# Handovers of a two-layer gated block on eight cores: order of the front's products, halved reductions, fewer dummy products

## The chip, the cores and the metric

The kernel runs on the eight cores of one Trainium2 chip; cores 0 to 3 are one die, 4 to 7 the other. The metric is the device time of the slowest core in microseconds (us); several runs are taken and the median is told. TensorE (PE in the rows) does the matrix products and the transposes, VectorE (DVE) reductions and two-operand arithmetic, ScalarE (ACT) evictions and functions, GpSimd (POOL) element-wise work beside them, SyncE (SP) most of the transfers. The engines run by themselves and meet at semaphores.

## The reference

The input is `x`, eight batches of 256 rows of 256, with a context of the same shape. Four parts are added to `x` in turn, each scaled by the tanh of a gate:

```python
x = x + jnp.tanh(g_xattn[0]) * _L0_xattn_ref(_layernorm(x), ctx, W, b)
x = x + jnp.tanh(g_ffn[0]) * _L0_ffn_ref(_layernorm(x), w_gate, w_up, w_down)
x = x + jnp.tanh(g_xattn[1]) * _L1_xattn_ref(ctx, _layernorm(x), W, b)
x = x + jnp.tanh(g_ffn[1]) * _L1_ffn_ref(_layernorm(x), ...)
```

The first is a product of the normalised rows plus the summed context's product. The second is a gated feed-forward of width 768, in which activations and weights are rounded to a scale that comes from the largest absolute value of the whole tensor: `up = qdq(x @ Wu.T)`, `gate = qdq(x @ Wg.T)`, `gate = qdq(gate * round(sigmoid(gate)))`, `o = qdq(gate * up)`, then `o @ Wd.T`. The third is an attention between the context and the normalised rows. The fourth is a layer of its own: an attention with eight query heads of which a gate picks two for each row, one shared key and value head and a relative-position score, and a feed-forward of sixteen experts of which a second gate picks two.

## The kernel before, in words

The maxima of the second part run over all eight batches. Every core therefore computes the first two parts up to the product `gate * up` for all 2048 rows, and takes from there only its own batch of 256 rows (two tiles of 128). Nothing is exchanged between cores.

Each engine has one instruction list, written out by hand; the order in the list is the order of execution, and semaphores are the only other rule. There is no planner. A wait holds up all that stands behind it on its engine.

*The front.* x comes in four loads of 512 KB. For each of the eight batches TensorE turns two tiles (`a_turn`, L1285), ScalarE copies the turned tiles (L1027), TensorE multiplies them (`a_product`, L1315, eight records of 256 columns), and VectorE takes the product in (`a_product_in`, L579) and signals `a_c0`. The list is turns 0 to 3, products 0, 1, 2, turns 4 and 5 (which need the third load), two short products (L1332), product 3, turns 6 and 7, products 4 and 5, the context's product, 6 and 7, then 16 small products (L1357) that end the front.

*Gate and up.* Products are split: each 32-bit operand is written as a high and a low part, and three products of the parts replace one full product (`split_product`, L1279). ScalarE evicts the results: for the up products `u_out` takes sign (L1149) and absolute value (L1150) of two rows of a bank pair, VectorE reduces the maxima (L744). The Sigmoid's table is loaded ahead of the first up product's eviction (L1141).

*The loop to the maximum.* Six times VectorE rounds the Sigmoid (L755), reduces an up maximum (L744) and multiplies (L761). Then two maxima go through TensorE to be taken over all partitions (`largest(3, 2, 1, 2)`, L1393), VectorE makes two scales (L657, L787, L789) and ScalarE begins to round the product into PSUM in nine units (L1185), with GpSimd rounding the up values beside it (L453) and VectorE multiplying (L796).

*The output.* One more maximum gives the factor `so`. ScalarE rounds the six parts `so_` (L1191), VectorE takes the rounding constant off (L811), TensorE multiplies with the down weights. GpSimd meanwhile splits query weights (L464 to L468) and then takes the powers (`pow_half`, L380) on which VectorE's normalisation waits.

*The tail.* Small attention: scores, exponential on ScalarE (L1202), turns (L1515), a copy of the turned tile on ScalarE (L1205), products (L1554). Then the gate, eight query heads (`m_query`: the first three heads, `SPLIT_Q`, as full products at L1582, the rest split at L1279), masks (L1597, evicted at L1223) with which VectorE picks the rows' heads (L920), the position scores (L1633), which are copied (L1231), written to a scratch tensor and read back with shifted rows (`skew_out`, `skew_in`, on the queues of SyncE and ScalarE), keys, scores (L1640), values (L1644), softmax on VectorE and ScalarE (L949, L1246, L959), turn of the probabilities (L1657), their copy (L1250), attention products (L1663), output products (L1670), and the sixteen experts.

Where TensorE has nothing to do, the list has dummy products (`warm(n, bank)`, L1292, two records each). Weights of the experts are split by ScalarE and GpSimd (`w1h`, `w1l`, L489, L491) and VectorE (`w2_low`, `w1_low`, L935) in their free time.

Of the kernel before, what the change touches and what calls it, by code (L numbers as in the profile page):

```python
# [13 lines left out]
F32 = mybir.dt.float32  # L14
# [42 lines left out]
def gated_block_kernel(nc, a, out):  # L57
    with ExitStack() as ctx:
# [81 lines left out]
        qwl = over("qwl", [P, KD, EA * HD], "xwbuf")  # L140
        qbh = over("qbh", [EA, HD], "xwbuf", 13824); qbl = over("qbl", [EA, HD], "xwbuf", 13952)
# [151 lines left out]
        def skew_in(engine, t):  # L293

            skewed = bass.AP(tensor=a["skew"].tensor, offset=a["skew"].offset + t * P * RELROW + P - 1,
                             ap=[[RELROW - 1, P], [TB * P * RELROW, 2], [1, S]])
            engine.dma_start(B[:, :, t, :], skewed).then_inc(m_rin[t], 16)

        @block.sync
        def _(sp):  # L300
# [44 lines left out]
            sp.wait_ge(u_mm, NCH * KF // 2)  # L345
# [16 lines left out]
        def _(pool):  # L362
# [110 lines left out]
            pool.wait_ge(q_hi, 1)  # L473
# [14 lines left out]
            for k in range(KD):  # L488
# [3 lines left out]
                    .then_inc(e_split, 1)  # L492
            for t in range(TB):
# [15 lines left out]
        def _(dve):  # L509
# [270 lines left out]
            dve.wait_ge(u_red, NCH * KF // 2)  # L780
            dve.wait_ge(g_prod, KF)
            nc.vector.tensor_reduce(pmax[:, 1:2], amx[:, 24:24 + NCH * KF // 2], AX.X, ALU.max)
            nc.vector.tensor_reduce(pmax[:, 2:3], amx[:, 40:40 + KF], AX.X, ALU.max).then_inc(mx_part, 1)
            for i in range(2):
                scale_of(ssp[:, i:i + 1], 3, 2, i * P, scm[:, i:i + 1].to_broadcast([P, P]), 1.0)
            after()
            then(nc.vector.reciprocal(cup[:], ssp[:]))  # L787
            after()
            nc.vector.tensor_tensor(cup[:], cup[:], snum[:], ALU.mult).then_inc(s_up, 1)  # L789
# [3 lines left out]
            for n, (first, last) in enumerate(out_units):  # L793
                dve.wait_ge(p_rnd, n + 1)
# [6 lines left out]
            scale_of(so[:, 0:1], 4, 7, 0, so[:, 2:3].to_broadcast([P, P]), 1.0 / QMAX)  # L801
# [214 lines left out]
        def _(act):  # L1016
# [121 lines left out]
            for m in range(KF):  # L1138
                g_out(3, m)
# [638 lines left out]
```

## Time and profile before

| | us |
|---|---|
| median of 3 runs | 236.14 (235.93 to 238.55) |
| profiled execution | 237.05 |
| span of core 5 in it, the slowest | 235.1 |
| spans of cores 0 to 3 | 233.4, 233.0, 234.0, 231.4 |
| spans of cores 4 to 7 | 234.0, 235.1, 235.0, 232.8 |
| busy on core 5: PE, DVE, ACT, POOL | 208.1, 182.7, 144.3, 120.8 |

The span runs from the first to the last instruction of a core. The profile tells for each engine how long it was busy, and TensorE's busy time contains the dummy products, so its 89% is not a bound by itself. The chain of waits follows the work that ended last back from the end, from each piece to what released it. The timeline lists an engine's groups of instructions with the idle time in front of each and what ended it. A matmul of full 32-bit operands shows as two records, the parts of a split product as one each.

### The profile page before, as it was taken

What the parts mean: (1) busy time and instruction counts of PE and PEld (TensorE: products, weight loads), DVE (VectorE), ACT (ScalarE), POOL (GpSimd) and SP (SyncE); (2) the same over time, 40 slices, a digit from 0 to 9 for tenths busy, and PEclk for the clock granted to TensorE, in tenths of its full rate; (3) what the DMA queues carried; (4) which work ended last, traced back from release to release, by engine and by line L of the source; (5) the groups of instructions that cost most, each with busy time, mean ns of one, the idle gap of its engine ahead of it and who ended that gap; (6) DMA issues with size and microseconds to landing.
All of it is one profiled execution on the core that took longest, in us unless ns stands there. A gap on an engine that the chain in (4) does not pass through costs nothing.

```text
span 235.0 us, 3506 instructions; the slowest of 8 cores (231.4 to 235.1 us)
## 1 busy us (share of the span) xinstructions
PE 208.1 (89%) x1228; PEld 179.7 (76%) x1228; DVE 182.7 (78%) x391; ACT 144.3 (61%) x263; POOL 120.8 (51%) x130
## 2 busy tenths in 40 slices
PE   3788999689799999999998249999999899999994
PEld 3777879568688887888887148777887687899993
DVE  0396999899996846799999699685688869875765
ACT  2036838547599546999999599693254630076460
POOL 5144857700448301999994399272399000564341
PEclk9999997999999999999999858999999999999999
DMA  4997394000000002000004997000000500000001
GB/s 76 293 252 274 94 322 115 3 0 0 0 0 3 1 0 92 0 0 0 0 3 149 328 291 304 0 3 0 1 3 0 156 0 3 0 0 3 1 0 45
DMA packets 7184, 16.54 MB, mean 70 GB/s; under 512 B 2264, under 2 KB 4864, under 8 KB 6656
## 3 DMA queue, kind: packets, MB, share of 16 engines
q1 hardware_dynamic: 6320, 15.86, 21.6%
q10 hardware_dynamic: 848, 0.47, 0.8%
q8 instruction: 9, 0.15, 0.2%
q14 instruction: 7, 0.06, 0.1%
HBM read 15.28 MB, written 1.05 MB: 69 GB/s over the span
## 4 chain that ended last, share of the span: by engine, by line
PE 44%; DVE 21%; ACT 14%; DMA 7%; POOL 5%; issue 5%; SPq 1%; DVEq 0%; ACTq 0%; POOLq 0%
PE ps L1279 19%; DMA x<-in_x 7%; DVE gbuf L761 5%; PE ps L1315 4%; ACT ps L1185 4%; PE ps L1292 3%; DVE amx L744 2%; DVE ubuf L796 2%; DVE sigbuf L755 2%; PE ps L1285 2%; PE ps L1694 2%; ACT gbuf L1077 2%; PE ps L1699 2%; ACT gbuf L1163 2%; PE ps L1695 2%
## 5 line engine op out<-in xcount | busy, mean ns | idle before, releaser
L1292 PE MATMUL ps<-ones,ident 128*128 128x128 f32 x288 | 43.2, 310 | 11.6 <-DVE amx L796 6.6
L1292 PEld LDWEIGHTS ps<-ones,ident 128*128 128x128 f32 x288 | 40.7, 222 | 13.1 <-DVE amx L796 7.2
L1279 PE MATMUL ps<-xqh,wTh 128*128 128x512 f32 x94 | 37.5, 399 | 0.0
L1279 PE MATMUL ps<-xql,wTh 128*128 128x512 f32 x94 | 36.7, 390 | 0.0
L1279 PE MATMUL ps<-xqh,wTl 128*128 128x512 f32 x94 | 36.6, 390 | 0.0
L446 POOL TENSOR_SCALAR gbuf<-gbuf,sg 128x512 f32<-128x512 f32 x20 | 23.4, 1189 | 15.0 <-DVE gbuf L766 15.0
L686 DVE TENSOR_REDUCE amx<-gbuf 128x1 f32<-128x512 f32 x24 | 15.7, 680 | 7.0 <-ACT gbuf L1102 6.9
L1279 PEld LDWEIGHTS ps<-xql,wTh 128*128 128x128 f32 x94 | 17.6, 188 | 3.8
L1279 PEld LDWEIGHTS ps<-xqh,wTl 128*128 128x128 f32 x94 | 17.7, 188 | 3.4
L1279 PEld LDWEIGHTS ps<-xqh,wTh 128*128 128x128 f32 x94 | 17.7, 188 | 3.4
L1011 DVE SCALAR_TENSOR_TENSOR ubuf<-ps,ubuf 128x256 f32<-128x256 f32 x32 | 13.7, 479 | 7.6 <-PE ps L1279 7.6
L380 POOL TENSOR_TENSOR gbuf<-gbuf,neghalf 128x1 f32<-128x1 f32 (+1 forms) x7 | 5.1, 738 | 26.7 <-DVE gbuf L983 20.7
L1102 ACT COPY gbuf<-ps 128x512 f32<-128x512 f32 x24 | 13.8, 589 | 7.1 <-PE ps L1279 7.1
L505 POOL TENSOR_TENSOR hidl<-ubuf,hidh 128x256 fp32r<-128x256 f32 x16 | 10.4, 647 | 13.1 <-ACT ubuf L1267 12.9
L453 POOL TENSOR_SCALAR ubuf<-ubuf,cup 128x1536 f32<-128x1536 f32 (+2 forms) x9 | 12.4, 1404 | 7.2 <-DVE cup L789 7.2
L796 DVE CUSTOM_DVE_ANT_0 ubuf<-ps,ubuf 128x1536 f32<-128x1536 int16 (+2 forms) x9 | 14.0, 1578 | 1.7 <-ACT ps L1185 1.6
L1315 PE MATMUL ps<-gbuf,ubuf 128*128 128x256 f32 x64 | 14.8, 384 | 0.4 <-DVE gbuf L567 0.4
L744 DVE TENSOR_REDUCE amx<-ubuf 128x1 f32<-128x1024 f32 x12 | 14.5, 1206 | 0.6 <-ACT ubuf L1150 0.6
L761 DVE CUSTOM_DVE_ANT_0 gbuf<-gbuf,sigbuf 128x2048 f32<-128x2048 f32 x6 | 14.4, 2402 | 0.6 <-ACT gbuf L1163 0.6
L1185 ACT ACTIVATE ps<-gbuf,magic,cup 128x1536 f32<-128x1536 f32 (+2 forms) x9 | 13.2, 1488 | 1.9 <-DVE cup L789 1.2
L394 POOL TENSOR_TENSOR ubuf<-ubuf,winv 128x1536 f32<-128x1536 f32 x2 | 5.6, 2783 | 16.4 <-DVE winv L527 16.4
L1315 PEld LDWEIGHTS ps<-gbuf,ubuf 128*128 128x128 f32 x64 | 11.8, 190 | 2.5 <-DVE gbuf L567 0.6
(319 smaller groups left out, 541.2 us busy)
## 6 DMA issues: line engine op xcount, KB each, us to landing
xwbuf<-in_L_ffn_ff_w SPq DMA_DIRECT2D x2, 2048.0 KB, 18.4
x<-in_x SPq DMA_DIRECT2D x4, 512.0 KB, 14.1
ubuf<-in_ctxT SPq DMA_DIRECT2D x2, 1024.0 KB, 18.3
xwbuf<-in_L_ffn_q_w SPq DMA_DIRECT2D x1, 1024.0 KB, 6.6
xwbuf<-in_L_ffn_o_w SPq DMA_DIRECT2D x1, 1024.0 KB, 10.1
gbuf<-in_L_ffn_w_gate SPq DMA_DIRECT2D x1, 768.0 KB, 20.7
ubuf<-in_L_ffn_w_up SPq DMA_DIRECT2D x1, 768.0 KB, 4.7
ubuf<-in_L_ffn_w_down SPq DMA_DIRECT2D x1, 768.0 KB, 6.3
```

The source lines that it names most:

```text
L446: nc.gpsimd.tensor_scalar(piece, piece, sg[:, 1:2], MAGIC, ALU.mult, ALU.add).then_inc(g_rnd, 1)
L453: nc.gpsimd.tensor_scalar(ubuf[:, first:last], ubuf[:, first:last], cup[:, 0:1], MAGIC, ALU.mult, ALU.add)\
L686: nc.vector.tensor_reduce(amx[:, n:n + 1], g[:, m, CH * j:CH * j + CH], AX.X, ALU.max, apply_absolute_value=True)\
L744: nc.vector.tensor_reduce(amx[:, 24 + n:25 + n], u[:, 2 * h:2 * h + 2, CH * j:CH * j + CH], AX.XY, ALU.max)\
L761: nc.vector.tensor_tensor_reduce(g[:, m, :], g[:, m, :], low16(sig[:, m % 2, :], U16), 1.0, 0.0, ALU.mult, ALU.max, amx[:, 40 + m:41 + m]) ...
L796: nc.vector.tensor_tensor_reduce(ubuf[:, first:last], low_half(product_rounded(n), I16), low_half(ubuf[:, first:last], I16), 1.0, 0.0, ALU ...
L1011: ins = nc.vector.scalar_tensor_tensor(acc[:, t, :], expert_out(e, t), nG[:, t, e:e + 1], acc[:, t, :], ALU.mult, ALU.add)
L1102: nc.scalar.copy(g[:, m, CH * j:CH * j + CH], bank(2 + n % 6)).then_inc(g_ev, 1)
L1185: nc.scalar.activation(product_rounded(n), gbuf[:, first:last], ACT.Identity, scale=cup[:, 1:2], bias=magic[:])\
L1279: ins = mm(out_, w[w_], v[v_], start=start and n == 0, stop=stop and n == 2, skip_group_check=True)
L1292: mm(ps[:, bank_, 0:P], ident[:], ones[:], start=True, stop=True, skip_group_check=True)
L1315: ins = mm(bank2(2 + b % 3)[:, t, :], xT[:, k, c0:c0 + P], w0s[:, k, :], start=(k == 0), stop=(k == KD - 1), skip_group_check=True)
```

## The change: what it does

- Front: product 1 waits for VectorE's intake of product 0 (`a_c0`), and product 2 moves behind turns 4 and 5.
- Up products: the first one is signalled and evicted row by row (`first_unit`), so SyncE's wait counts one more; the Sigmoid's table is loaded six evictions earlier.
- Scales: the up maximum is reduced and sent through TensorE before the last product, the product's maximum after it; two scale steps instead of one joint; GpSimd starts at the first. VectorE rounds the first of the nine units, ScalarE the other eight.
- Output: `so` is signalled one step earlier, VectorE rounds the first of the six parts; GpSimd takes the attention's two powers before the bias remainder.
- Small attention: VectorE copies the first turned tile; one dummy product between the two turns instead of two behind them.
- Queries: all heads are split products; ScalarE makes the first three heads' high parts (`qwh_first`), VectorE the low parts; the first two heads begin with the products that don't need the low part of the rows (`first_queries`); the first selection moves into the gate's steps.
- Position scores: they start one mask earlier and before the keys' first product; values come before scores; 192 of 256 columns are read back and GpSimd fills the rest with zeros; ScalarE issues its read before two weight copies; one remainder (`w1_low(0)`) moves from VectorE to GpSimd, one (`w2_low(2)`) behind the values.
- Softmax: 20 dummy products become 6, 2, 2 and 1 with waits between them and 1 behind the first turn; the attention products of each tile follow their turn, the second tile's after the first group of output products.

```diff
+            first = t * (S - RELW)
+            skewed = bass.AP(tensor=a["skew"].tensor, offset=a["skew"].offset + t * P * RELROW + P - 1 + first,
+                             ap=[[RELROW - 1, P], [TB * P * RELROW, 2], [1, RELW]])
+            engine.dma_start(B[:, :, t, first:first + RELW], skewed).then_inc(m_rin[t], 16)
...
-            sp.wait_ge(u_mm, NCH * KF // 2)
+            sp.wait_ge(u_mm, NCH * KF // 2 + 1)
...
+            for t in range(TB):
+                pow_half(rs2[:, 0, t:t + 1], ve2[:, 0, t:t + 1], c_var, t + 1, tail_rstd)
             nc.gpsimd.tensor_tensor(qbl[:], qb[:], qbh[:].bitcast(F32), ALU.subtract).then_inc(q_lo, 1)
             for t in range(TB):
-                pow_half(rs2[:, 0, t:t + 1], ve2[:, 0, t:t + 1], c_var, t + 1, tail_rstd)
-            for t in range(TB):
                 pow_half(rs2[:, 1, t:t + 1], ve2[:, 1, t:t + 1], m_var, t + 1, tail_rstd)
...
+            for t in range(TB):
+                outside = slice(RELW, S) if t == 0 else slice(0, S - RELW)
+                nc.gpsimd.memset(B[:, :, t, outside], 0.0).then_inc(e_split, 1)
+            pool.wait_ge(e_hi, EF // 4 + 1)
+            nc.gpsimd.tensor_tensor(w1l[:, 0, SECOND_HALF], w1[:, 0, SECOND_HALF], w1h[:, 0, SECOND_HALF].bitcast(F32), ALU.subtract)\
+                .then_inc(e_low, 1)
...
+                if not units:
+                    dve.wait_ge(u_red, NCH * KF // 2)
+                    nc.vector.tensor_reduce(pmax[:, 1:2], amx[:, 24:24 + NCH * KF // 2], AX.X, ALU.max).then_inc(mx_part, 1)
...
+            def scale_and_factor(i, k):
+                scale_of(ssp[:, i:i + 1], k, (2, 6)[i], i * P, scm[:, i:i + 1].to_broadcast([P, P]), 1.0)
+                after()
+                then(nc.vector.reciprocal(cup[:, i:i + 1], ssp[:, i:i + 1]))
+                after()
+                nc.vector.tensor_tensor(cup[:, i:i + 1], cup[:, i:i + 1], snum[:, i:i + 1], ALU.mult).then_inc(s_up, 1)
...
+            scale_and_factor(0, 3)
+            scale_and_factor(1, 4)
+            dve.wait_ge(s_up, 2)
+            dve.wait_ge(kw_ready, 2)
+            first, last = out_units[0]
+            nc.vector.tensor_scalar(product_rounded(0), gbuf[:, first:last], cup[:, 1:2], MAGIC, ALU.mult, ALU.add).then_inc(w_deq0, 1)
...
-            then(nc.vector.tensor_tensor(so[:, 1:2], so[:, 1:2], so[:, 2:3], ALU.mult))
-            after()
+            nc.vector.tensor_tensor(so[:, 1:2], so[:, 1:2], so[:, 2:3], ALU.mult).then_inc(s_o, 1)
+            dve.wait_ge(s_o, 1)
             dve.wait_ge(o_own, 2)
-            nc.vector.tensor_tensor(so[:, 3:4], so[:, 0:1], tg[:, 2:3], ALU.mult).then_inc(s_o, 1)
-            for m in range(KF):
-                dve.wait_ge(o_rnd, m + 1)
+            then(nc.vector.tensor_scalar(so_[:, 0], so_[:, 0], so[:, 1:2], MAGIC, ALU.mult, ALU.add))
+            after()
+            nc.vector.tensor_scalar(oq[:, 0], so_[:, 0], -MAGIC, None, ALU.add).then_inc(o_q, 1)
+            for m in range(1, KF):
+                dve.wait_ge(o_rnd, m)
                 nc.vector.tensor_scalar(oq[:, m], so_[:, m], -MAGIC, None, ALU.add).then_inc(o_q, 1)
...
+                if t == 0:
+                    dve.wait_ge(c_pturn, 1)
+                    nc.vector.tensor_copy(pxT[:, :, 0:P], ps[:, 6, 0:S].rearrange("p (k q) -> p k q", k=TB)).then_inc(kv_ready, 1)
+            dve.wait_ge(q_hi, 1)
+            nc.vector.tensor_tensor(qwl[:, :, 0:SPLIT_Q * HD], qw[:, :, 0:SPLIT_Q * HD], qwh_first[:].bitcast(F32), ALU.subtract)\
+                .then_inc(m_rel, 1)
...
+                if first_query:
+                    dve.wait_ge(m_qmm, 1)
+                    nc.vector.tensor_copy(qsel, query(0).unsqueeze(1).to_broadcast([P, 2, S])).then_inc(m_qsel, 1)
...
-            w2_low(2)
-            w1_low(0)
             dve.wait_ge(m_kvmm, 2)
             nc.vector.tensor_tensor(val, ps[:, 0, 0:2 * HD].rearrange("p (k h) -> p k h", k=2),
                                     vb[:].unsqueeze(1).to_broadcast([P, 2, HD]), ALU.add).then_inc(m_v, 1)
+            w2_low(2)
             for t in range(TB):
                 dve.wait_ge(m_smm, t + 1)
+                dve.wait_ge(e_split, 2 * KD + t + 1)
...
+            def first_unit():
+                for i in range(2):
+                    act.wait_ge(u_mm, i + 1)
+                    nc.scalar.activation(sgnu[:, i, :], ps[:, 2 + i, 0:S], ACT.Sign)
+                    ins = nc.scalar.activation(u[:, i, 0:CH], bank(2 + i), ACT.Abs)
+                ins.then_inc(u_ev, 1)
             def u_out(j, h):
                 n = 3 * j + h
-                act.wait_ge(u_mm, n + 1)
+                if n == 0:
+                    return first_unit()
+                act.wait_ge(u_mm, n + 2)
...
             act.wait_ge(s_o, 1)
-            for m in range(KF):
+            act.wait_ge(o_own, 2)
+            for m in range(1, KF):
...
+            act.wait_ge(ld_qo, 32)
+            nc.scalar.copy(qwh_first[:], qw[:, :, 0:SPLIT_Q * HD]).then_inc(q_hi, 1)
             for t in range(TB):
                 act.wait_ge(c_nmax, t + 1)
                 nc.scalar.activation(px[:, t, :], px[:, t, :], ACT.Exp, bias=cnm[:, t:t + 1], accum_out=cz[:, t:t + 1]).then_inc(c_exp, 1)
-            for t in range(TB):
-                act.wait_ge(c_pturn, t + 1)
-                nc.scalar.copy(pxT[:, :, t * P:(t + 1) * P], ps[:, 6 + t, 0:S].rearrange("p (k q) -> p k q", k=TB)).then_inc(c_pT, 1)
+            act.wait_ge(c_pturn, TB)
+            nc.scalar.copy(pxT[:, :, P:2 * P], ps[:, 7, 0:S].rearrange("p (k q) -> p k q", k=TB)).then_inc(c_pT, 1)
...
+            act.wait_ge(m_rout[1], 16)
+            skew_in(act, 1)
             for k in range(KD):
                 nc.scalar.copy(w1h[:, k, SECOND_HALF], w1[:, k, SECOND_HALF]).then_inc(e_hi, 1)
-                if k == 0:
-                    act.wait_ge(m_rout[1], 16)
-                    skew_in(act, 1)
...
             a_product(0)
+            pe.wait_ge(a_c0, 1)
             a_product(1)
-            a_product(2)
             a_turn(4)
             a_turn(5)
+            a_product(2)
...
-            warm(5, 2)
-            largest(3, 2, 1, 2)
+            warm(3, 2)
+            largest(3, 1, 1, 2)
+            pe.wait_ge(g_prod, KF)
+            warm(1, 7)
+            largest(4, 1, 2, 6, P)
...
+                if t == 0:
+                    warm(1, 0)
+            for t in range(TB):
+                if t == 0:
+                    pe.wait_ge(kv_ready, 2)
+                else:
+                    pe.wait_ge(c_pT, 1)
...
+            def first_queries():
+                pe.wait_ge(m_rel, 3)
+                pe.wait_ge(q_hi, 2)
+                for e in range(2):
+                    for n, w in enumerate((lambda e, k: qwl[:, k, e * HD:(e + 1) * HD], query_high)):
+                        for k in range(KD):
+                            mm(query(e), w(e, k), mTh[:, k, :], start=(n == 0 and k == 0), stop=False, skip_group_check=True)
+                pe.wait_ge(q_lo, 3)
+                for e in range(2):
+                    for k in range(KD):
+                        ins = mm(query(e), query_high(e, k), mTl[:, k, :], start=False, stop=(k == 1), skip_group_check=True)
+                    ins.then_inc(m_qmm, 1)
...
-            keys(0)
-            pe.wait_ge(m_mask, EA)
             pe.wait_ge(m_rel, 2)
             for t in range(TB):
+                pe.wait_ge(m_mask, EA - 1 + t)
                 for j in range(2):
                     pe.wait_ge(m_qT, j + 1)
                     ins = mm(ps[:, 6 + t, j * RELW:(j + 1) * RELW], qT[:, j, t * P:(t + 1) * P], relx[:, t, :],
                              start=True, stop=True, skip_group_check=True)
                 ins.then_inc(m_rmm, 1)
+            keys(0)
...
-            warm(20, 6)
-            for t in range(TB):
+            warm(6, 6)
+            pe.wait_ge(m_exp, 1)
+            warm(2, 6)
+            pe.wait_ge(m_exp, 2)
+            warm(2, 6)
+            pe.wait_ge(m_p, 1)
+            warm(1, 6)
+            def probabilities_turn(t):
                 pe.wait_ge(m_p, 2 * t + 2)
                 for k in range(TB):
                     for j in range(2):
                         ins = nc.tensor.transpose(ps[:, 6 + t, (2 * k + j) * P:(2 * k + j + 1) * P], pm[:, j, t, k * P:(k + 1) * P], ident[:])
                 ins.then_inc(m_pturn, 1)
-            pe.wait_ge(m_v, 1)
-            for t in range(TB):
+            def attend(t):
                 pe.wait_ge(m_pT, t + 1)
                 for k in range(TB):
                     ins = mm(ps[:, (3, 0)[t], 0:2 * P], val[:, k, :], pmT[:, k, :, t * P:(t + 1) * P], start=(k == 0), stop=(k == TB - 1),
                              skip_group_check=True)
                 ins.then_inc(m_pv, 1)
+            probabilities_turn(0)
+            pe.wait_ge(m_v, 1)
+            warm(1, 7)
+            attend(0)
+            probabilities_turn(1)
             for t in range(TB):
                 for n, (first, last) in enumerate(CTX_GROUPS[t]):
+                    if t == 0 and n == 1:
+                        attend(1)
```

## Rows read from the trace of the kernel before

**Rows 1.** The spans of the cores: core, span, mean granted TensorE clock

```profile
core 0: 233.4 us, clock 0.978
...
core 5: 235.1 us, clock 0.971
...
core 6: 235.0 us, clock 0.971
```

**Rows 2.** Timeline of core 5's front: start, us, engine, line, operation, tiles, count, [idle before]

```profile
12.34 5.45 PE L1315 MATMUL ps<-gbuf,ubuf 128*128 128x256 f32 x24
...
14.54 0.87 DVE L579 SCALAR_TENSOR_TENSOR sigbuf<-ps,rs,x 128x256 f32<-128x256 f32 x2
...
19.24 1.09 PE L1285 MATMUL ps<-ident,x 128*128 128x128 f32 x8 [1.45 <-DMA x<-in_x]
...
20.98 3.32 PE L1315 MATMUL ps<-gbuf,ubuf 128*128 128x256 f32 x8
```

**Rows 3.** The same view of core 6

```profile
20.86 1.09 PE L1285 MATMUL ps<-ident,x 128*128 128x128 f32 x8 [0.77 <-DMA x<-in_x]
...
22.61 1.97 PE L1315 MATMUL ps<-gbuf,ubuf 128*128 128x256 f32 x8
```

**Rows 4.** Busy time by stretch, core 5: length, PE, PEld, DVE, ACT, POOL, clock, DMA share, GB/s

```profile
22.00:24.00 2.00, 2.00 (x6) 1.54 (x5) 1.93 (x10) 1.24 (x6) 2.00 (x5) 0.50 0.27 109
...
134.00:144.30 10.30, 5.94 (x27) 5.94 (x28) 9.50 (x13) 9.79 (x7) 10.30 (x8) 0.50 1.00 289
...
187.00:192.00 5.00, 5.00 (x44) 4.75 (x43) 3.53 (x17) 2.08 (x8) 0.00 (x0) 1.00 0.15 52
```

**Rows 5.** Chain of waits, core 5, 90 to 160 us: start, length, engine, tile, line

```profile
92.74 0.60 ACT x L1149
...
128.61 2.27 DVE gbuf L761
...
131.28 0.72 PE ps L1393 x4
...
133.03 3.48 ACT ps L1185 x3
...
150.53 3.08 ACT x L1191 x6
...
158.63 0.41 POOL qbl L468
```

**Rows 6.** Chain of waits, core 5, 160 to 204 us

```profile
162.50 0.45 PE ps L1292 x4
...
169.95 1.83 PE ps L1582 x8
...
174.84 0.77 PE ps L1279 x6
...
180.29 1.58 PE ps L1633 x8
```

**Rows 7.** Line 491 in 170 to 200 us: count, duration min/median/max in ns, first and last start

```profile
L491 POOL TENSOR_TENSOR w1l<-xwbuf,w1h x2: 2361/2379/2397, 176.1 to 179.6; 128x1024 fp32r<-128x1024 f32 x2
```

**Rows 8.** DMA issues in 178 to 192 us: tiles, queue, KB, us to landing

```profile
gbuf<-skew SPq DMA_DIRECT2D x1, 256.0 KB, 4.0
```

**Rows 9.** Timeline of core 5, end of the attention

```profile
190.19 0.62 DVE L959 TENSOR_SCALAR gbuf<-gbuf 128x256 f32<-128x256 f32 x2
...
191.82 1.04 PE L1657 MATMUL ps<-ident,gbuf 128*128 128x128 f32 x8
...
195.28 7.38 PE L1670 MATMUL ps<-xwbuf,ubuf 128*128 128x256 f32 x32
```

**Rows 10.** The same view of core 6

```profile
189.10 0.61 DVE L959 TENSOR_SCALAR gbuf<-gbuf 128x256 f32<-128x256 f32 x2
...
191.71 1.04 PE L1657 MATMUL ps<-ident,gbuf 128*128 128x128 f32 x8
```

**Rows 11.** The same view of core 0

```profile
190.12 0.66 PE L1657 MATMUL ps<-ident,gbuf 128*128 128x128 f32 x4 [0.26 <-DVE gbuf L959]
```

More of the change, by code:

```diff
@@ L140, in gated_block_kernel @@
         qwl = over("qwl", [P, KD, EA * HD], "xwbuf")
+        qwh_first = over("qwh_first", [P, KD, SPLIT_Q * HD], "x", TB * D + 2560)
         qbh = over("qbh", [EA, HD], "xwbuf", 13824); qbl = over("qbl", [EA, HD], "xwbuf", 13952)
@@ L873, in _, with gating @@
                 affine(mT, t, 0, t, m_turned, m_xnT)
-            def gating(lg, E, top, tidx, tif, td, te, den, gj, hot, ghot, G, scale, logits, d_done, e_done, gate_done):
+            def gating(lg, E, top, tidx, tif, td, te, den, gj, hot, ghot, G, scale, logits, d_done, e_done, gate_done,
+                       first_query=False):
                 dve.wait_ge(logits, 1)
@@ L1137, in _ @@
             g_out(2, 5)
+            nc.scalar.activation(early[:], zero[:], ACT.Sigmoid)
             for m in range(KF):
                 g_out(3, m)
-            nc.scalar.activation(early[:], zero[:], ACT.Sigmoid)
+            def first_unit():
[4 more added lines that the diff above has]
+                ins.then_inc(u_ev, 1)
             def u_out(j, h):
                 n = 3 * j + h
-                act.wait_ge(u_mm, n + 1)
+                if n == 0:
+                    return first_unit()
+                act.wait_ge(u_mm, n + 2)
                 pair = ps[:, 2 + 2 * h:4 + 2 * h, :]
@@ L1180, in _ @@
             act.wait_ge(kw_ready, 2)
-            act.wait_ge(s_up, 1)
+            act.wait_ge(s_up, 2)
             for n, (first, last) in enumerate(out_units):
+                if n == 0:
+                    continue
                 if n >= 2:
@@ L1474, in u_product @@
                                             [x_[:, k, CH * j:CH * j + CH] for x_ in (xqh, xql)], k == 0, k == KD - 1)
-                if 1 in rows:
+                if 1 in rows or n == 0:
                     ins.then_inc(u_mm, 1)
@@ L1509, in _ @@
                 warm(n, 6)
-            largest(4, 1, 0, 7)
+            largest(5, 1, 0, 7)
             warm(9, 6)
@@ L1635, in _ @@
                 ins.then_inc(m_rmm, 1)
+            keys(0)
             keys(1).then_inc(m_kvmm, 1)
+            for t in range(TB):
+                for k in range(KD):
+                    ins = mm(ps[:, 0, t * HD:(t + 1) * HD], mT[:, k, t * P:(t + 1) * P], vw[:, k, :],
+                             start=(k == 0), stop=(k == 1), skip_group_check=True)
+            ins.then_inc(m_kvmm, 1)
             pe.wait_ge(m_k, 1)
@@ L1641, in _ @@
                 ins.then_inc(m_smm, 1)
-            for t in range(TB):
-                for k in range(KD):
-                    ins = mm(ps[:, 0, t * HD:(t + 1) * HD], mT[:, k, t * P:(t + 1) * P], vw[:, k, :],
-                             start=(k == 0), stop=(k == 1), skip_group_check=True)
-            ins.then_inc(m_kvmm, 1)
             pe.wait_ge(m_hT, 2)
```

63 lines of the change are left out of this document (21 added, 42 removed).

## The prediction

> **What bounds the kernel now.** I read the spans of the cores first: eight cores run the same program and the time is that of the slowest, core 5 (235.1 us), with core 6 at 235.0; core 0 (233.4) matters as well, since what is won in one place is not won on each core [rows 1]. Next I read the chain of work that ended last, from 90 us on. It goes from engine to engine: ScalarE while it evicts the up products, VectorE in the loop with products of 2.27 us, a relay of short steps at the scales, ScalarE in the rounding, GpSimd in front of the small attention, TensorE for most of what follows [rows 5, 6]. So no engine bounds the whole; the change cuts at the handovers, and a handover is worth its own gap and no more. Last I read the timeline of the front. Core 5's TensorE does three products in one piece, stands still for 1.45 us until the third load of x lands, and then goes on without a pause to the end of the front [rows 2]; core 6 waits for the same load until 20.86 [rows 3]. What the front gains or loses therefore reaches the end.
>
> The profiled execution took 237.05 us: core 5's 235.1 and 1.95 around it. It is 0.91 above the median of 236.14. I make the sum on spans and take the difference off the median.
>
> **The change, part by part** (minus is faster).
>
> *The front.* Three products are a group of 24 matmul records of 5.45 us [rows 2], 1.82 each. After the change product 1 waits for VectorE's intake of product 0. On core 5 product 0 ends at 12.34 + 1.82 = 14.16 and the intake runs 14.54 to 15.41, so TensorE waits 1.25. Product 2 moves behind the turns that need the load. Behind product 1 are queued turns 4 and 5, ScalarE's copies of them, and product 3. Where the load comes late (cores 0, 5, 6), the 1.25 us lies in time that was idle anyway, but product 2's 1.82 no longer does: it stands behind the load, in the busy stretch. On these cores I take +1.82. Where the load is early, the wait alone counts, +1.25. Below, the bound is 0 if product 2 fits into a pause that the records don't show; above, 1.82. I take 1.82 because no pause is seen behind the load.
>
> The clock belongs to this. On core 5 it stood at 0.50 between 22 and 24 [rows 4], that is at 1.2 instead of 2.4 GHz, after the 1.45 us pause; the eight records of product 3 took 3.32 there, against 1.97 on core 6 [rows 2, 3], after a pause of 0.77. One fall costs 1.35. After the change core 5 stands still for 1.25 and again from about 17.2 to 19.24. I leave the fall of core 5 where it is and add none on the other cores.
>
> *Up products and the Sigmoid table.* ScalarE's 0.60 for the first sign row and the eviction behind it [rows 5] start when the first half is done, not both. ScalarE then works on the first half while TensorE does the second, and of its sign and eviction about one sign instruction is left behind the second half: at most −0.6. It takes two smaller instructions for each larger one, so the gain can be eaten: 0. I take −0.55, as ScalarE goes from there to the loop without a pause. SP's load waits for one count more; its weights are wanted 60 us later, so that costs nothing.
>
> *Scales and first rounded unit.* The relay from the maximum to ScalarE's rounding runs 130.88 to 133.03, 2.14 us, 0.72 of it four TensorE records for two maxima [rows 5]. One of the two now goes ahead. Half of the four records is 0.36, and one of the two scale steps leaves the chain; against that stands one more short reduction ahead of the last product. Net −0.15. VectorE does the first unit itself, so ScalarE's first three units (3.48 [rows 5]) lose the first: −0.4. VectorE's own instruction comes in a stretch where it was busy 9.50 of 10.30 us [rows 4]; if it binds there, the 0.4 is gone. −0.55 together, from +0.3 to −1.0.
>
> *Output rounding and the two powers.* ScalarE's six roundings are 3.08 [rows 5]; one goes to VectorE, −0.51, and one short step leaves the relay before it, some 0.2. GpSimd's bias remainder, 0.41 [rows 5], goes behind the power that VectorE waits for. These are in series, 1.1 in all, but TensorE's down products end in between and let me take −0.7 at most; from −0.3 to −1.1.
>
> *Small attention.* Four dummy records of 0.45 between the turns and the products leave the chain [rows 6]; VectorE copies the first half while ScalarE does the second exponential. −0.45. VectorE's new subtraction of 768 columns has until the first products end, at about 162.50 + 0.9. The nearest row is GpSimd's of 1024 columns, 2.36 to 2.40 [rows 7]; three quarters of it, 1.8, would be 0.9 too long, half of that just fits, and I take the half: from +0.45 to −0.45.
>
> *Query products.* Two heads cost 1.83 and a third 0.92 as full products, 0.77 each as split ones [rows 6]: 2.75 becomes 2.31. −0.4. The new wait on the remainder stands in front of all queries; if VectorE is late with it, up to 0.5 comes back.
>
> *Position scores and their round trip.* The eight records at 180.29 [rows 6] waited for the last mask and for the keys' first product. The first four now need one mask less and nothing of the keys: −0.5. The read back takes 4.0 us for 256 KB [rows 8] and moves a quarter less in as many rows. From 0 (rows set the time) to −1.0 (bytes set it); −0.3, nearer the first, as the rows are short. ScalarE's second read is issued ahead of two weight copies, which then wait behind it: they are wanted after 204. The remainder moved to GpSimd costs 2.4 us there [rows 7], in a stretch where GpSimd did nothing at all [rows 4], so nothing.
>
> *Dummy products before the turn.* Twenty dummies stand in front of the turn and keep TensorE busy for all of 187 to 192 [rows 4]. On core 5 the first probabilities are ready at 190.19 + 0.62 and the turn starts at 191.82: 1.0 is won. On core 6 it is 189.10 + 0.61 against 191.71, 2.0 [rows 9, 10]. On core 0 the turn already waits for VectorE [rows 11], so nothing. Where the dummies go, the 0.8 of the part above is won as well; before, they would have hidden it. Against this one attend product of about 0.8 moves into the stretch that TensorE bounds, 32 records of 7.38 [rows 9]. Both parts together: −1.0 on core 5, −2.0 on core 6, 0 on core 0.
>
> **Sum.** The five middle parts: −0.55 − 0.55 − 0.7 − 0.45 − 0.4 = −2.65 on all cores. Core 5: −2.65 − 1.0 + 1.82 = −1.83, 233.3. Core 6: −2.65 − 2.0 + 1.82 = −2.83, 232.2. Core 0: −2.65 + 1.82 = −0.83, 232.6. The slowest is at 233.3, 1.8 below; from the median, 234.3.
>
> **Rivals.** *The front costs nothing.* If the products' order doesn't matter or the fuller work behind the load spares core 5 the fall (1.35), then core 5 comes to 231.5 or 231.8, core 0 to 230.8 or 232.6, and the median to 231.8 to 233.5. For it: the clock fell on one core of eight only. Against: TensorE's stretch has no pause. 0.22.
>
> *The clock falls on more cores in the front.* Core 6 had 0.77 of pause ahead of its load and would have 1.25 and some 1.3; with a fall (1.35 and 0.35 in the turns) it ends at 233.9, and the median is 234.9; 235.2 if core 5's fall lasts longer too. The Trainium skill ("TensorE: Matmul & The Clock Gate", Part 1: The HAM clock gate) says that the throttled state is the default and that activity releases it; by that rule a TensorE that is held back more falls more readily, and the time would be that 234.9. The trace agrees on core 5 (0.50 behind 1.45 us of pause) and shows on core 6 that 0.77 is borne. 0.18.
>
> *The clock falls behind the missing dummies (the side that is slower).* From about 186.5 to 190.3 TensorE now has 11 dummies instead of 20 and stands still for some 2.5 us of 3.8 in pieces. A fall there meets the attention, 7.38 us that TensorE bounds. One as in the front costs 1.35: 235.6. One as from 134.0 to 144.3, where the clock stayed at 0.50 for all 10.3 us [rows 4], costs 7 to 8: 242. It decides from some 1.8 us of work at half clock on, as each us of it costs one more. For it: the pauses. Against: dummies stand between them, and the clock was at 1.00 from 187 to 192 [rows 4]. Slower than before 0.12, by over 2% 0.04.
>
> *The relays don't give what they hold.* Each handover has a second wait right behind the first (VectorE in the rounding, down products, the remainder ahead of the queries). With half of 2.65, core 5 is at 234.6 and the median at 235.6, or 236.4 if the round trip stays as it is. 0.13.
>
> **Numbers.** 0.35 is left for the forecast, 234.3. The low end, 231.2, is the first rival's 231.8 with the round trip's further 0.7 in part; the high end, 237.0, covers half relays and a first fall behind the dummies. Outside lie the long fall and a front without cost with all bounds good, some 0.15. A difference of 2% (4.7 us, about what a measurement of this kernel can tell from no change) needs under 231.4 or over 240.9: 0.12 and 0.04, from the first and the third rival; 0.84 lies between.
>
> **What would show it.** The front: a gap of about 1.2 before product 1 and the end of the front's last products 1.8 later than before on cores 5, 6 and 0, counted from the load; as before, the first rival. The clock row at 20 to 26 and at 186 to 200. The relay from the last product to VectorE's first rounded multiply at 1.5 to 2 us less. ScalarE's six roundings as five. The turn directly behind VectorE's probabilities on all cores; if it waits for a dummy or for the read back, that part's gain is smaller. A median under 232 or over 236.5 says that the front or the clock was read wrongly.

## The result and the profile after

Over 20 runs of each, the kernel before takes 236.95 us in the median and the changed one 235.37: the ratio is 0.9924, with a 95% interval from 0.9903 to 0.9946, so 1.8 us are gained, 1.3 to 2.3 by the interval. Two of the changed kernel's 20 runs (248.65 and 237.01) fell in a slower state of the chip and the ratio leaves them out; the median of the other 18 is 235.1. The forecast was 1.8 and a median of 234.3 (before's own median over these runs lies 0.8 above the one the forecast started from); the range of 231.2 to 237.0 holds the time. The change is real and well under 2%.

One profiled execution of the changed kernel took 234.23 us. Its spans answer to [rows 1]:

```profile
core 0: 229.5 us, clock 0.974
...
core 5: 230.4 us, clock 0.983
core 6: 232.4 us, clock 0.961
```

That is 2.7 us under before's slowest core, more than the 1.8 of all runs: it was a good execution. Over the runs of all eight cores, the mean span of a core fell from 233.3 to 231.2, by 2.1.

The front, in the timeline of core 6 (start, us, engine, line, operation; line 1354 was 1315, 1324 was 1285), answers to [rows 3]:

```profile
13.08 1.99 PE L1354 MATMUL ps<-gbuf,ubuf 128*128 128x256 f32 x8 [0.40 <-DVE gbuf L575]
...
16.21 1.99 PE L1354 MATMUL ps<-gbuf,ubuf 128*128 128x256 f32 x8 [1.13 <-DVE sigbuf L587]
...
18.92 1.09 PE L1324 MATMUL ps<-ident,x 128*128 128x128 f32 x8 [0.71 <-DMA x<-in_x]
...
19.85 1.89 PE L1354 MATMUL ps<-gbuf,ubuf 128*128 128x256 f32 x8
```

The one group of 24 is cut in three: 1.13 us of pause for VectorE's intake, another 0.71 for the load, and product 2 only behind it. The first pause is there on every core (1.13, and 0.97 on cores 2 and 5). The second is on cores 1, 4 and 6 alone (0.80, 0.37, 0.71); on the others the load had landed before TensorE came to it. Before, it was cores 0, 5 and 6 that waited, so a late load belongs to the execution and not to the core. In every core of this trace the front ends 17.3 to 17.7 us after turn 4 begins, where before it was 15.6 to 15.65 (17.3 on core 5, whose clock fell).

The middle, in the timeline of core 6, answers to the fourth and fifth lines of [rows 5]: ScalarE starts with the second unit, and five output roundings remain.

```profile
132.67 1.21 ACT L1223 ACTIVATE ps<-gbuf,magic,cup 128x1024 f32<-128x1024 f32 x1 [0.73 <-DVE cup L796]
...
149.77 2.57 ACT L1230 ACTIVATE x<-x,magic,so 128x256 f32<-128x256 f32 x5 [1.90 <-DVE so L824]
```

ScalarE's rounding and VectorE's multiply behind it release each other in turn. The timeline of core 6 shows who waits for whom, before and then after:

```profile
134.89 1.23 DVE L796 CUSTOM_DVE_ANT_0 ubuf<-ps,ubuf 128x1024 f32<-128x1024 int16 x1 [0.41 <-ACT ps L1185]
...
136.45 1.76 DVE L796 CUSTOM_DVE_ANT_0 ubuf<-ps,ubuf 128x1536 f32<-128x1536 int16 x1 [0.33 <-ACT ps L1185]
```

```profile
134.31 3.19 ACT L1223 ACTIVATE ps<-gbuf,magic,cup 128x1536 f32<-128x1536 f32 x2 [0.44 <-DVE amx L815]
...
135.98 1.76 DVE L815 CUSTOM_DVE_ANT_0 ubuf<-ps,ubuf 128x1536 f32<-128x1536 int16 x1 [0.56 <-ACT ps L1223]
```

Before, VectorE waited 0.41 and then 0.33 us for ScalarE. Now the first of these waits is gone, but ScalarE stands still for 0.44 until VectorE has multiplied, and VectorE's next wait for ScalarE is 0.56. GpSimd, which rounds the up values beside them, ends each unit 0.5 to 2.1 us before VectorE multiplies it on this core, so it holds up nothing.

The end of the attention, in the timeline of core 6, answers to [rows 10], and the reads of the position scores (tiles, queue, KB, us to landing) to [rows 8]:

```profile
183.99 2.91 PE L1331 MATMUL ps<-ones,ident 128*128 128x128 f32 x20
...
186.72 0.62 DVE L986 TENSOR_SCALAR gbuf<-gbuf 128x256 f32<-128x256 f32 x2
...
187.46 0.60 PE L1720 MATMUL ps<-ident,gbuf 128*128 128x128 f32 x4
```

```profile
gbuf<-skew SPq DMA_DIRECT2D x1, 192.0 KB, 2.7
gbuf<-skew ACTq DMA_DIRECT2D x1, 192.0 KB, 2.8
```

The first probabilities are ready at 187.34 and the turn starts 0.12 later; before, it started 2.0 later.

### The profile page after: what moved, and what is told of

The parts are those of the page before. It is cut to its first block, busy times and chain, and to the rows that moved or that the text cites. A ratio compares the mean times of both kernels' runs of the same rounds, so it can differ in the third digit from the quotient of the medians.

```text
span 232.4 us, 3488 instructions; the slowest of 8 cores (229.5 to 232.4 us)
## 1 busy us (share of the span) xinstructions
PE 206.5 (89%) x1214; PEld 179.8 (77%) x1214; DVE 183.9 (79%) x396; ACT 143.9 (62%) x263; POOL 123.6 (53%) x133
## 3 DMA queue, kind: packets, MB, share of 16 engines
HBM read 15.15 MB, written 1.05 MB: 70 GB/s over the span
## 4 chain that ended last, share of the span: by engine, by line
PE 46%; DVE 20%; DMA 9%; ACT 9%; POOL 8%; issue 5%; SPq 1%; DVEq 0%; POOLq 0%
PE ps L1318 19%; DMA x<-in_x 7%; DVE gbuf L769 5%; POOL ubuf L455 5%; PE ps L1354 5%; PE ps L1331 3%; DVE amx L752 3%; PE ps L1572 2%; PE ps L1324 2%; DVE sigbuf L763 2%; PE ps L1765 2%; ACT gbuf L1104 2%; PE ps L1770 2%; ACT gbuf L1199 2%; ACT sigbuf L1195 2%
## 5 line engine op out<-in xcount | busy, mean ns | idle before, releaser
L1331 PE MATMUL ps<-ones,ident 128*128 128x128 f32 x268 | 42.4, 316 | 12.3 <-DVE amx L815 6.2
L1331 PEld LDWEIGHTS ps<-ones,ident 128*128 128x128 f32 x268 | 39.0, 226 | 14.5 <-DVE amx L815 7.1
L1318 PEld LDWEIGHTS ps<-xqh,wTl 128*128 128x128 f32 x94 | 17.7, 188 | 3.4
L1318 PEld LDWEIGHTS ps<-xqh,wTh 128*128 128x128 f32 x94 | 17.7, 188 | 3.4
L1223 ACT ACTIVATE ps<-gbuf,magic,cup 128x1536 f32<-128x1536 f32 (+1 forms) x8 | 12.6, 1580 | 1.8 <-DVE amx L815 1.0
## 6 DMA issues: line engine op xcount, KB each, us to landing
ubuf<-in_ctxT SPq DMA_DIRECT2D x2, 1024.0 KB, 17.3
```

What stands on the lines that cost most here:

```text
L1223: nc.scalar.activation(product_rounded(n), gbuf[:, first:last], ACT.Identity, scale=cup[:, 1:2], bias=magic[:])\
L1318: ins = mm(out_, w[w_], v[v_], start=start and n == 0, stop=stop and n == 2, skip_group_check=True)
L1331: mm(ps[:, bank_, 0:P], ident[:], ones[:], start=True, stop=True, skip_group_check=True)
```

## The experiments

All times are against the kernel before, run beside them on the same chip. Beside the ratio of the slowest core's time I give the mean span of all cores over the runs, as it is steadier: before has 233.3.

**The front alone.** The kernel before with

```diff
 a_product(0)
+pe.wait_ge(a_c0, 1)
 a_product(1)
-a_product(2)
 a_turn(4)
 a_turn(5)
+a_product(2)
```

> The kernel before with the front's change alone (wait for the intake behind product 0, product 2 behind turns 4 and 5). If the front costs what the prediction took, the cores on which the third load is late end 1.8 us later and the others 1.0 to 1.25: ratio to before 1.005 to 1.008. If the order is free, because the time behind the load is set by something else, ratio 1.000. If the new pauses let the clock fall on more cores, ratio 1.010 or more and 0.50 in the clock between 18 and 26 us on several cores.

Measured: 1.0067 (1.0026 to 1.0108), 1.6 us slower; mean span 234.6. The clock was 1.00 from 18 to 26 us on all cores. So the front costs about what was taken and doesn't throw the clock down there. In this trace the clock does fall at 46 to 50 us, on cores 0 and 6; this comes up again below.

**The changed kernel with the old front** (the same lines the other way).

> The changed kernel with the front as before, all else kept. If the front costs 1.0 to 1.8, this is the fastest of the four: 2.6 to 3.6 us below before, ratio 0.985 to 0.989. If the front is free, as the changed kernel: 0.992. If the front's order gains by itself (fuller work behind the load, no fall of the clock), above 0.994.

Measured: 0.9871 (0.9816 to 0.9926), 233.53 us; mean span 229.5. All else gains 3.1 us in the slowest core and 3.8 in the mean, and the front takes about half of it back. Both directions agree.

**The wait alone and the place alone.** In the changed kernel, once product 2 goes back ahead of the turns, once the wait goes.

```diff
 a_product(0)
 pe.wait_ge(a_c0, 1)
 a_product(1)
+a_product(2)
 a_turn(4)
 a_turn(5)
-a_product(2)
```

> The changed kernel with product 2 back in front of turns 4 and 5, but still with the wait behind product 0. If product 2's place behind the load is what costs (the prediction's 1.82 on late cores), this is nearly as fast as with the whole old front: ratio to before 0.988. If the wait costs, as the changed kernel: 0.992 or above, because the 1.1 us of wait then stands in front of product 2 as well.

Measured: 0.990 (0.985 to 0.995), mean span 230.9.

```diff
 a_product(0)
-pe.wait_ge(a_c0, 1)
 a_product(1)
```

> The changed kernel without the wait behind product 0, product 2 still behind turns 4 and 5. If the place of product 2 costs, as the changed kernel: 0.991 to 0.993 (on cores with an early load the wait's 1.1 us is saved, on those with a late load nothing). If the wait costs, nearly as the old front: 0.987 to 0.989.

Measured: 0.9916 (0.9877 to 0.9956), mean span 230.3. The two ratios don't tell the halves apart. The mean spans, each known to about 0.2, are 229.5 with the old front, 230.9 with the wait alone, 230.3 with the place alone and 231.2 with both, so either half costs. The mean over cores of the front's end goes the same way: 34.25 us with the old front, 35.27 with the wait alone, 34.85 with the place alone, 35.60 with both, in one trace each.

Where each half costs is seen in the length of the front. On cores where TensorE doesn't wait for the load, product 0's start to the front's end is 20.88 us with the old front, 22.28 with the wait alone (all eight cores) and with both halves, and 20.88 with the place alone (core 4): the wait costs 1.40 and the place nothing. From turn 4 to the front's end it is 15.60 with the old front and with the wait alone, but 17.33 to 17.39 with the place alone: where the load is waited for, the place of product 2 costs 1.7 behind it. With the place alone TensorE waits for the load on all cores but core 4, for up to 1.77 us.

**Twenty dummies again.** In the changed kernel:

```diff
-warm(6, 6)
-pe.wait_ge(m_exp, 1)
-warm(2, 6)
-pe.wait_ge(m_exp, 2)
-warm(2, 6)
-pe.wait_ge(m_p, 1)
-warm(1, 6)
+warm(20, 6)
```

> The changed kernel with 20 dummy products in one piece ahead of the turn, as before, in place of 6, 2, 2 and 1 with waits. If the dummies stood in front of the turn, as the prediction says, the turn is again 1 to 2 us behind the probabilities, more by the 0.8 that the position scores gained: 1.5 us slower than the changed kernel, ratio to before 0.998. If the read back sets the time, the same as the changed kernel, 0.992.

Measured: 0.9975 (0.9943 to 1.0007), mean span 231.7. In its trace the stretch from the scores' copy to the turn is 8.67 us in the mean, against 7.70 in the changed kernel and 9.49 before. So the dummies were in the way.

**No dummies.** The same lines and the one dummy behind the first turn left out.

> The changed kernel without the eleven dummies ahead of the turn and without the one behind the first turn. If the clock needs them, it stands at 0.50 for part of 185 to 200 us, and the time is 1.4 to 7 us above the changed kernel: ratio to before 0.998 to 1.02. If the waits' other work is enough, 0.992 or, by the one dummy of 0.2 behind the turn, 0.991.

Measured: 0.9989 (0.9959 to 1.0019), mean span 232.8. Core 7 in stretches (us, length, busy of PE, PEld, DVE, ACT, POOL, then the clock), this kernel first and the changed one behind it:

```profile
184.00:186.00 2.00, 0.00 (x0) 0.00 (x0) 1.44 (x7) 1.59 (x6) 1.80 (x1) 0.69 0.03 10
186.00:192.00 6.00, 3.99 (x12) 2.78 (x12) 3.79 (x14) 1.51 (x6) 0.00 (x0) 0.50 0.00 0
```

```profile
184.00:186.00 2.00, 1.74 (x13) 1.41 (x12) 1.78 (x10) 1.68 (x7) 1.10 (x1) 1.00 0.00 0
186.00:192.00 6.00, 5.00 (x27) 4.13 (x27) 5.35 (x11) 1.17 (x2) 0.00 (x0) 1.00 0.01 3
```

And the timeline's line in which TensorE comes back:

```profile
187.19 1.09 PE L1713 MATMUL ps<-ident,gbuf 128*128 128x128 f32 x4 [4.49 <-DVE gbuf L986]
```

A pause of 4.49 us, then 1.2 GHz for the turn, the attention product and the first output products: 2.05 for four records that take 1.13 at 2.4 GHz. The clock fell on all eight cores of this trace (0.50 to 0.56 from 186 to 192). The mechanism of the third rival is there, and in the changed kernel's trace the eleven dummies hold it off. The Trainium skill ("TensorE: Matmul & The Clock Gate", Part 1: The HAM clock gate) says that activity releases the throttle; this pair of traces agrees.

In all ten traces with the eleven dummies, 5 cores of 80 fell all the same (core 0 with the wait alone, core 2 with the place alone, and one core each of three kernels below). On such a core the stretch behind the turn grew by 1.1 to 1.9 us. With twenty dummies no core of 24 fell.

**Dummies at 45 us.** On four of eight cores of the changed kernel (1, 2, 4 and 6) the clock fell at a place that the prediction didn't look at. Core 2, from 44 to 50 us:

```profile
44.00:46.00 2.00, 0.51 (x2) 0.51 (x3) 0.97 (x4) 0.00 (x0) 1.05 (x3) 0.89 0.00 0
46.00:50.00 4.00, 4.00 (x24) 3.80 (x22) 2.60 (x12) 1.38 (x3) 0.00 (x0) 0.63 0.00 0
```

TensorE stood still for 2.10 us ahead of the first maximum (1.74 on core 0, whose clock stayed). Such cores reach the loop 0.8 to 1.4 us later, counted from the front's end. The old front, with

```diff
 pe.wait_ge(a_ss, NT)
-warm(3, 0)
+warm(9, 0)
 largest(1, 1, 0, 7)
```

> The changed kernel with the old front and six more dummy products ahead of the first maximum at 45 us, where TensorE stood still for 1.74 us and the clock was at 0.50 from 46 to 50 on four of eight cores. If that fall costs the 0.8 us that such cores are behind the others at the loop, this is 0 to 0.8 us faster than the old front alone: ratio to before 0.984 to 0.987, and the clock at 46 to 50 us is 1.00 on all cores. If the dummies are too late to matter or stand in front of the maximum, 0.987 or above.

Measured: 0.9852 (0.9804 to 0.9901), 232.90 us, mean span 229.2. Core 2:

```profile
44.00:46.00 2.00, 1.54 (x14) 1.30 (x13) 1.90 (x10) 0.59 (x1) 0.00 (x0) 1.00 0.00 0
46.00:50.00 4.00, 3.61 (x22) 2.89 (x21) 3.62 (x11) 2.29 (x5) 0.00 (x0) 1.00 0.00 0
```

The clock is 1.00 there on all cores, and the stretch is 62.3 us on each, where the old front alone has 63.4 on one core of eight and the changed kernel 63.1 to 63.7 on four. The time itself, 0.9852 beside 0.9871, is no difference that these runs can tell. Its median is the lowest of all versions.

**The full read back.** The old front, with whole rows read as before:

```diff
-first = t * (S - RELW)
-ap=[[RELROW - 1, P], [TB * P * RELROW, 2], [1, RELW]])
+ap=[[RELROW - 1, P], [TB * P * RELROW, 2], [1, S]])
...
-nc.gpsimd.memset(B[:, :, t, outside], 0.0).then_inc(e_split, 1)
```

> The changed kernel with the old front and the position scores read back in full rows of 256 columns, as before, without GpSimd's zeros. If the bytes set the read's time, as the prediction took in part, 0.3 us slower than the old front alone (at most 1.0): ratio to before 0.988 to 0.991. If the number of rows sets it, 0.987.

Measured: 0.989 (0.9841 to 0.9941); mean span 229.8, 0.3 above the old front alone, which is the prediction's 0.3, but with 0.2 to 0.3 of uncertainty on each mean. The traces settle the read itself: from issue to landing it takes 3.24 us in the mean for whole rows (48 reads in three traces) and 2.86 for 192 columns (176 reads in eleven), so it lands 0.3 to 0.4 sooner. The time from the scores' copy to VectorE's first use varies from 4.1 to 6.0 us between cores, whichever width is read, so that how much of this reaches the end can't be told from these runs.

**Three single steps**, one execution each, on v1, the version with the six dummies: the stretches compared have the same length on all eight cores within 0.03 us, except behind the turn on a core whose clock fell. GpSimd's powers behind the bias remainder again:

```diff
+nc.gpsimd.tensor_tensor(qbl[:], qb[:], ..., ALU.subtract).then_inc(q_lo, 1)
 pow_half(rs2[:, 0, t:t + 1], ve2[:, 0, t:t + 1], c_var, t + 1, tail_rstd)
-nc.gpsimd.tensor_tensor(qbl[:], qb[:], ..., ALU.subtract).then_inc(q_lo, 1)
```

> The old front with the six dummies (v1), and GpSimd's two powers behind the bias remainder again, as before. If that move gave its 0.41 us, the stretch from VectorE's last output rounding to its first step of the small attention is 6.05 instead of 5.64 us on all cores. If TensorE's scores are what VectorE waits for there, the stretch is 5.7 at most: the move gave under 0.1.

Measured: 5.73 against 5.64 us. The move gives 0.09. In v1, core 0, VectorE (line 866) waits for TensorE and not for the power:

```profile
153.66 1.08 POOL L382 TENSOR_TENSOR gbuf<-gbuf,neghalf 128x1 f32<-128x1 f32 x2
...
154.55 0.48 DVE L866 SCALAR_TENSOR_TENSOR gbuf<-ps,gbuf,sigbuf 128x256 f32<-128x256 f32 x1 [0.82 <-PE ps L1584]
```

The keys' first product and the last mask ahead of the position scores again:

```diff
+keys(0)
+pe.wait_ge(m_mask, EA)
 pe.wait_ge(m_rel, 2)
 for t in range(TB):
-    pe.wait_ge(m_mask, EA - 1 + t)
     ...                     # the position scores
-keys(0)
```

> v1 with the keys' first product in front of the position scores and with the wait for the last mask, as before. If starting earlier gave the 0.5 us of the prediction, the stretch from the gate's product to the first position score is 11.17 instead of 10.67 us on all cores; if VectorE's bias step on the picked queries is late next, 10.8 to 10.9.

Measured: 10.97 against 10.68 us. The move gives 0.30, not 0.5; that is nearer to the second expectation. In the changed kernel, core 2, the products wait for VectorE's bias step:

```profile
176.79 0.75 DVE L952 TENSOR_TENSOR gbuf<-gbuf,ps 128x256 f32<-128x256 f32 x2
...
177.35 1.54 PE L1688 MATMUL ps<-relx,gbuf 128*128 128x192 f32 x8 [0.16 <-DVE gbuf L952]
```

The second attention product ahead of all output products:

```diff
 probabilities_turn(1)
+attend(1)
 for t in range(TB):
     for n, (first, last) in enumerate(CTX_GROUPS[t]):
-        if t == 0 and n == 1:
-            attend(1)
```

> v1 with the second tile's attention product ahead of all output products, as before. If its place inside the output products costs the 0.66 us by which that stretch grew, the stretch from the turn of the probabilities to the end of the attention's sum falls from 11.89 to 11.3 us, as before the change. If ScalarE's copy of the second turn (0.58) is then waited for, it stays at 11.9 or grows.

Measured: 12.01 against 11.89 us. Its place inside the output products is not what lengthened that stretch (11.29 before the change); it saves 0.12.

**The softmax by tile.** On v1:

```diff
 for t in range(TB):
     ...                     # scores of tile t
-for t in range(TB):
     ...                     # division of tile t
```

> v1 with VectorE's list of the softmax by tile: scores and division of the first tile, then those of the second, in place of both tiles' scores first. If the turn of the first tile now waits for the second tile's read back only because VectorE's list has it in front, the stretch from the copy of the position scores to the turn falls from 7.1 to 8.7 us to about 6.5 on cores with a late second read, the stretch behind it grows by up to 0.5, and the ratio to before is 0.982 to 0.985. If ScalarE's exponentials of the second tile, which stand in front of its copy of the first turn, are what is waited for next, the gain is given back there: 0.985 or above.

Measured: 0.9859 (0.9839 to 0.9879), mean span 230.1, 0.9 above v1. The turn comes 8.25 us behind the scores' copy in the mean, against 7.66, but 0.66 of this is the read, which landed later in that execution (copy to VectorE's first use 5.07 against 4.41). Counted from VectorE's first use, the turn comes after 2.7 to 4.2 us, in v1 after 2.7 to 3.9: nothing is won there. The loss is behind the turn, from which the attention's sum ends after 12.89 us on all cores, against 11.89 in v1 (13.01 on the core whose clock fell). TensorE on core 2, this kernel first and v1 behind it:

```profile
185.01 1.13 PE L1724 MATMUL ps<-gbuf 128*128 128x256 f32 x4 [1.05 <-ACT gbuf L1288]
...
187.53 1.13 PE L1739 MATMUL ps<-xwbuf,ubuf 128*128 128x256 f32 x4 [0.95 <-DVE ubuf L998]
```

```profile
185.38 1.13 PE L1725 MATMUL ps<-gbuf 128*128 128x256 f32 x4 [0.45 <-ACT gbuf L1289]
...
187.50 1.13 PE L1740 MATMUL ps<-xwbuf,ubuf 128*128 128x256 f32 x4 [0.56 <-DVE ubuf L999]
```

ScalarE's copy of the first turn now stands behind the second tile's exponentials, and TensorE waits 1.05 us for it instead of 0.45, then 0.95 instead of 0.56 for VectorE. That is the expectation's second condition.

On cores 0, 3 and 4 the first exponential is late as well. Core 4 shows the reason:

```profile
181.84 1.99 ACT L1279 CAST w1h<-xwbuf 128x1024 fp32r<-128x1024 f32 x2 [3.69 <-DMA skew<-gbuf]
181.88 0.42 DVE L976 CUSTOM_DVE_ANT_0 gbuf<-ps,gbuf 128x256 f32<-128x256 f32 x1 [0.81 <-DMA gbuf<-skew]
...
183.74 0.50 ACT L1284 ACTIVATE gbuf<-gbuf 128x256 f32<-128x256 f32 x1
```

ScalarE's first exponential starts 1.86 us behind the scores (0.47 where nothing is in the way), because both weight copies stand in front of it, held up by the new wait ahead of its own read. VectorE's list now has the first tile's division in front of the second tile's scores, so these wait for that exponential as well and start only at 185.89.

## Why the prediction was right, and where it missed

The gain and the mechanism came out: the front gives back about half of what all else gains. That the forecast of 1.8 was met to a tenth is in part luck. The sums by core did not come out: forecast were 233.3, 232.2 and 232.6 for cores 5, 6 and 0, and the trace has 230.4, 232.4 and 229.5. Which core is late changes from one execution to the next, and the mean span fell by 2.1. The steps, by the stretches of the two traces (before to after, mean over the cores where they differ, otherwise the value on all of them):

- *Front, +1.82 on late cores and +1.25 elsewhere.* Behind an awaited load +1.72, and +1.40 from product 0 to the front's end where no load is awaited (the pause is 1.13 there, where 1.25 was taken). The runs of the front alone give +1.6 for the slowest core and +1.3 in the mean; taken out of the changed kernel, the front gives 1.7 in the mean. Right, but which cores are late was not: they are 1, 4 and 6 here. That core 5's clock falls again was wrong: in the six traces with the new front or half of it no core of 48 fell between 18 and 26 us; in the eight with the old front 2 of 64 did.
- *Up products, −0.55.* From the front's end to the first product of the loop 62.9 to 62.3: −0.6 on the cores with full clock.
- *Scales and first unit, −0.55.* From the loop's first product to the last rounded multiply +0.16, −0.37 and −0.27: −0.48. The rounding itself gave 0.27 of the 0.4, as ScalarE and VectorE wait for each other behind the first unit.
- *Output and powers, −0.7.* −0.71. The sum was right since the cap was; of its parts, the power's move gives 0.09 and not 0.41.
- *Small attention, −0.45.* −0.43. VectorE's new subtraction takes 0.95 us and fits, as it was taken.
- *Queries −0.4, position scores −0.5.* Together −0.62 to the first position score. With 0.30 for the position scores, 0.32 is left for the queries; this is a difference and was not run alone. The step that failed is the 0.5: it took the keys and the last mask for the whole wait, and VectorE's bias step was 0.2 behind them.
- *Round trip and turn.* From the scores' copy to the turn 9.44 (9.86 on core 0) to 7.1 to 8.4; behind it +0.60 to the end of the sum, where 0.8 was taken. Net of that and with the 0.33 that the position scores gained ahead of the copy, core 5 gained 1.06, core 6 1.7 and core 0 2.5. The prediction had 1.0, 2.0 and 0. Core 0's 0 was mis-sized: it rested on one slow read, and the time from the scores' copy to VectorE's first use belongs to the execution and not to the core (5.70 us on core 0 before, 4.28 after).
- *The attend product, +0.8 behind the turn.* The size is near, the reason was wrong: with that product moved back the stretch is 0.12 longer. Core 6, before and then after:

```profile
193.07 1.97 PE L1663 MATMUL ps<-gbuf 128*128 128x256 f32 x8 [0.33 <-ACT gbuf L1250]
```

```profile
188.73 1.13 PE L1726 MATMUL ps<-gbuf 128*128 128x256 f32 x4 [0.45 <-ACT gbuf L1289]
...
190.86 1.13 PE L1741 MATMUL ps<-xwbuf,ubuf 128*128 128x256 f32 x4 [0.55 <-DVE ubuf L999]
```

TensorE now waits 0.45 for ScalarE's copy and 0.55 for VectorE; before, 0.33 and, ahead of the output products, 0.13. With the one dummy (0.22) that covers the 0.60. It is read from the trace; no run took these waits out alone.

- *ScalarE's wait ahead of the weight copies, taken as free.* Missed: the exponentials stand behind the copies too. In the changed kernel the first exponential is 0.5 to 0.8 us behind the scores on cores 1, 5 and 7, against 0.47; 0.3 at most, and hidden there since the turn waits for the second tile. In the softmax by tile it shows on three cores.

Of the rivals, the front without cost is refuted by both front runs. The second rival is refuted behind the load; the clock does fall in the first half, but at 46 to 50 us. The third came in no core of the changed kernel's trace, but without the dummies it came on all eight, and with eleven on 5 cores of 80, where it cost 1.1 to 1.9 us; the prediction's smaller price was 1.35. The fourth is refuted by the sums: the middle gave 2.2 of 2.25 us before the queries.

That the dummies hold the clock at 46 to 50 us is shown: with six more ahead of the maximum no core of 40 fell there (five traces, pause 0.41 us), without them 22 of 72 (nine traces, pause 1.74 to 2.11). Whether the new front makes the fall more frequent stays open: without the six dummies 14 cores of 32 fell with the whole new front, 5 of 24 with the old one and 3 of 16 with half of it, and these are too few traces to tell them apart.

## What to carry to other kernels

When several handovers are changed together, size each from its own gap and ask what is late next; here the three that missed (0.41, 0.5 and the rounding's 0.4) each had a second wait right behind the first. Work moved behind a transfer costs its length where the transfer is late (1.7 here) and nothing where it is early, and a wait ahead of the transfer costs where it is early (1.40 here); so work that can be done before the transfer should not be moved past it. Dummy products belong where the pause is and must end when the data come: eleven with waits between them gave 0.5 us of mean span over twenty in one piece, and 1.6 over none. The clock held on 75 of 80 cores with the eleven and on 24 of 24 with the twenty, too few to tell the two apart.

## What the runs showed of the hardware

The length of one pause alone doesn't tell a fall of TensorE's clock from none. In the front, the clock fell behind 1.45 us of pause (core 5 before) and 1.76 (core 4 of the kernel with the keys first), and stayed at 1.00 behind 1.45 and 1.77 (cores 5 and 0 with the place alone). At 45 us, 1.74 us was borne on core 0 of the changed kernel and not on core 6.

The eleven dummies were not always enough. The clock from 186 to 192 us was 0.72 on one core each of the wait alone, the place alone, v1 and the powers behind the remainder, and 0.57 on one of the attend product first.

The read back of 192 KB took 2.86 us to land and that of 256 KB in as many rows 3.24, so a quarter fewer bytes gave 0.38 us.
